# Local attention on TensorE: mask and query products on 64x64 tiles, probability turns as pairs of 128x64 products

**Profiler page.** The page is one execution under the profiler, slowest core; times in us unless marked ns, Lnnn a source line. Parts: engine busy times, 40 slices in busy tenths (PEclk is TensorE's granted clock), DMA queues, the critical chain, the costliest instruction groups (busy, mean ns, idle before and its releaser), DMA issues. The chain is left out here.

```text
span 1271.9 us, 36743 instructions
## 1 busy us (share of the span) xinstructions
PE 1164.0 (92%) x15984; PEld 868.3 (68%) x15984; DVE 762.9 (60%) x1402; ACT 625.0 (49%) x1191; POOL 241.9 (19%) x232
## 2 busy tenths in 40 slices
PE   8999997998887799999879999999999999978776
PEld 5333335876776678777757778777877889866454
DVE  2994115766754577777745656565655655556572
ACT  2997763433677444444444443444344444442361
POOL 3200001760498422222231000000100000003000
PEclk9666998999999799999989999999999999989998
DMA  5910000000000012221127300000000000042002
GB/s 118 130 12 1 1 2 2 5 2 1 2 2 1 24 43 56 55 52 41 30 59 172 76 2 3 10 10 2 2 13 7 2 3 2 2 88 47 1 1 67
DMA packets 63644, 36.40 MB, mean 29 GB/s; under 512 B 31325, under 2 KB 62109, under 8 KB 63485
## 3 DMA queue, kind: packets, MB, share of 16 engines
q1 hardware_dynamic: 63101, 32.99, 12.6%
q10 hardware_dynamic: 384, 1.07, 0.4%
HBM read 22.38 MB, written 2.21 MB: 19 GB/s over the span
## 5 line engine op out<-in xcount | busy, mean ns | idle before, releaser
L1239 PE MATMUL sp_y<-hankel,sp_ut 128*64 128x256 f16 (+1 forms) x1536 | 138.0, 272 | 0.0
L1235 PE MATMUL sp_y<-hankel,sp_late 128*64 128x258 f16 (+1 forms) x1024 | 110.8, 273 | 0.5 <-DMA sp_late<-sp_ut 0.5
L1223 PE MATMUL sp_y<-hankel,sp_ut 128*64 128x512 f16 x768 | 110.8, 380 | 0.0
L1387 DVE TENSOR_TENSOR sp_sums_lo<-sp_y,sp_sums_hi 128x512 bf16<-128x512 f32 x128 | 85.2, 687 | 42.5 <-ACT sp_sums_hi L1351 42.2
L1223 PE MATMUL sp_y<-hankel_sum,sp_ut 128*64 128x512 f16 x768 | 110.6, 380 | 0.0
L1239 PEld LDWEIGHTS sp_y<-hankel,sp_ut 128*64 128x64 f16 x1536 | 96.7, 109 | 0.2
L1351 ACT CAST sp_sums_hi<-sp_y 128x512 f16<-128x512 f32 x128 | 71.8, 588 | 48.8 <-PE sp_y L1239 48.0
L1360 ACT CAST sp_sums_hi<-sp_whole 128x512 f16<-128x512 f32 x64 | 42.9, 671 | 101.4 <-DVE sp_whole L1393 101.4
L1235 PEld LDWEIGHTS sp_y<-hankel,sp_late 128*64 128x64 f16 x1024 | 71.5, 109 | 28.0 <-DMA sp_late<-sp_ut 0.9
L1304 PE MATMUL sp_o<-sp_sums_hi,mix 128*64 128x128 f16 (+2 forms) x1024 | 87.9, 272 | 1.0 <-DVE sp_sums_lo L1396 1.0
L1393 DVE TENSOR_TENSOR sp_whole<-sp_y,sp_shared 128x512 f32<-128x512 f32 x64 | 44.2, 691 | 70.6 <-PE sp_y L1239 70.6
(11 more groups left out here) (384 smaller groups left out, 2786.2 us busy)
## 6 DMA issues: line engine op xcount, KB each, us to landing
hankel<-phi_rows SPq DMA_DIRECT2D x32, 160.0 KB, 3.1
hankel_sum<-phi_rows SPq DMA_DIRECT2D x32, 128.2 KB, 3.3
win_xt<-normed SPq DMA_DIRECT2D x64, 56.0 KB, 2.0
ex_w<-in_L_ffn_weight SPq DMA_DIRECT2D x1, 2080.0 KB
m_plus<-in_L_ffn_M_phi_plus SPq DMA_DIRECT2D x2, 1024.0 KB, 14.0
m_minus<-in_L_ffn_M_phi_minus SPq DMA_DIRECT2D x2, 1024.0 KB, 16.3
sp_late<-sp_ut SPq DMA_DIRECT2D x32, 64.0 KB, 2.1
out<-x SPq DMA_DIRECT2D x8, 256.0 KB, 3.8
```

The costliest lines, as they stand in the source:

```text
L1223: mm = nc.tensor.matmul(out[HALF[a], :, :], ut[g % 2][:, hu, b, s, a, :], table[:, hf, 2 * j:2 * j + 2, lo + 1 - a:lo + 1 - a + SPAN], sta ...
L1235: nc.tensor.matmul(out[HALF[a], :, 0:P + a], late[g % 2][:, piece, b, s, a, :], m.hankel[:, 0, some, 1 - a:CORNER], start=opens and piece ...
L1239: mm = nc.tensor.matmul(out[HALF[a], :, P + a:SPAN], ut[g % 2][:, hu, b, s, a, :], m.hankel[:, hf, some, CORNER:CORNER + P - a], start=Fal ...
L1387: nc.vector.tensor_tensor(summed(sums_lo, b, r), by_parity(y_ps[r]), summed(sums_hi, b, r), ALU.subtract).then_inc(y_c[r], 1)
```

**Timings so far.**

- median of 3 runs: 1279.37 us (1277.97 to 1285.25)
- the profiled execution, its own time: 1273.63 us
- its span: 1271.9 us, 36743 instructions
- granted TensorE clock, mean: 0.946 of full
- TensorE matmul busy: 1164.0 us (92%), 15984 records
- TensorE weight load busy: 868.3 us (68%)
- VectorE, ScalarE, GpSimd busy: 762.9 us (60%), 625.0 us (49%), 241.9 us (19%)

**Reference program.**

```python
    def _L2_attn_setup():
        EMB, HEADS, K = (64, 8, 32)
        ...
        s = 1.0 / np.sqrt(e).astype(np.float32)
        Wq = jax.random.normal(ks[1], (e * h, e), jnp.float32) * s
        Wk = jax.random.normal(ks[2], (e * h, e), jnp.float32) * s
        Wv = jax.random.normal(ks[3], (e * h, e), jnp.float32) * s
        Wu = jax.random.normal(ks[4], (e, h * e), jnp.float32) * (1.0 / np.sqrt(h * e).astype(np.float32))
        bu = jnp.zeros((e,), jnp.float32)
```

```python
q = (Wq_h^T Wk_h) applied to norm(x)[t]          # merged query-key matrix
s = q . norm(x)[t-32 .. t] + mask                # -1e30 outside the window
p = exp(s - max(s)) / sum
x[t] += sum over h of (Wu_h Wv_h) (p @ norm(x)[t-32 .. t]) + bu
```

**Patch.** The query products (contraction over 64 rows, 128 output columns of the array) are each cut in two: 16 products on 64x64 tiles. The mask products go from 2 over 16 rows and 128 array columns to 4 on 64x64 tiles, with the mask and the row selector laid out twice, in the upper and lower 64 partitions, padded with zeros. The 8 transposes of 128x128 become 16 ordinary products with the identity as moving operand, on 128x64 tiles. In the order of the body the tile shapes then change twice a chunk (64x64 for attend, mask and scores and for the queries, 128x64 for output and turns). The constants are made once, on GpSimd, early in the program.

```diff
@@ query
                     for n in range(HP):
-                        for p in range(2):
-                            mm = nc.tensor.matmul(q_ps[:, p, n, :], m.win_qk[HALF[p], n, :], m.pieces[HALF[p], i, WINDOW:PIECE], start=True, stop=True)
+                        for c in range(2):
+                            for p in range(2):
+                                mm = nc.tensor.matmul(q_ps[HALF[c], p, n, :], m.win_qk[HALF[p], n, c * C:(c + 1) * C], m.pieces[HALF[p], i, WINDOW:PIECE],
+                                                      start=True, stop=True)
@@ scores
-                    for r in range(2):
-                        nc.tensor.matmul(corners(s_ps[:, r, 0:NW * KEYS]), m.win_rows[:, :], corners(m.win_mask[:, :]), start=True, stop=True, skip_group_check=True)
+                    for c in range(2):
+                        for r in range(2):
+                            nc.tensor.matmul(corners(s_ps[HALF[c], r, 0:NW * KEYS]), m.win_rows[HALF[r], :], corners(m.win_mask[HALF[r], :]),
+                                             start=True, stop=True, skip_group_check=True)
@@ turn_probs
-                                mm = nc.tensor.transpose(t_ps[:, r, p, jj, :], probs[:, v:v + 2, :].rearrange("p a n -> p (a n)"), m.ident[:, :])
+                                for c in range(2):
+                                    mm = nc.tensor.matmul(t_ps[HALF[c], r, p, jj, :], probs[:, v + c, :], m.ident[:, :], start=True, stop=True)
@@ masks
-        for n in range(NW):
-            nc.gpsimd.tensor_copy(m.win_mask[:, n * KEYS:(n + 1) * KEYS], mask[:, :])
-            nc.gpsimd.tensor_copy(m.win_rows[:, n * SUB:(n + 1) * SUB], m.ident[0:SUB, 0:SUB])
+        nc.gpsimd.memset(m.win_mask[:, :], 0.0).then_inc(mk, 1)
+        nc.gpsimd.memset(m.win_rows[:, :], 0.0).then_inc(mk, 1)
+        pool.wait_ge(mk, 8)
+        for half in range(2):
+            some = slice(half * C, half * C + SUB)
+            nc.gpsimd.tensor_copy(m.win_mask[some, :].rearrange("p (v k) -> p v k", k=KEYS), mask[:, :].rearrange("p (v k) -> p v k", v=1).to_broadcast([SUB, NW, KEYS]))
+            for n in range(C // SUB):
+                nc.gpsimd.tensor_copy(m.win_rows[some, n * SUB:(n + 1) * SUB], m.ident[0:SUB, 0:SUB])
@@ hybrid_program
-        m.win_mask, m.win_rows, m.win_bias = sb("win_maskb", [SUB, NW * KEYS], BF16), sb("win_rows", [SUB, P], BF16), sb("win_bias", [P, 1])
+        m.win_mask, m.win_rows, m.win_bias = sb("win_maskb", [P, NW * KEYS], BF16), sb("win_rows", [P, C], BF16), sb("win_bias", [P, 1])
```

**Estimate beforehand.** The prediction took a loop from TensorE through VectorE and GpSimd to bound each local attention chunk: 6.29 to about 6.8 us, plus 0.5 us times 32, plus 16 us, giving 1295 us, between 1283 and 1308.

**Effect.** New time over old: 1.0159, so slower.

The changed kernel takes 1297.26 us (median of 4 runs, 1293.16 to 1300.06) against 1278.67 us for the kernel before in the same comparison: a ratio of 1.0159, 95% interval 1.0124 to 1.0194. It is 18.6 us, or 1.6%, slower, and the interval leaves out 1. The profiled execution took 1299.36 us, at a mean granted clock of 0.943 against 0.946 before.

What follows compares the result with a forecast made beforehand.

Steps and rivals of the forecast that it cites:

- The turns will be 32 records and take 1.9 to 2.05 us: Local attention, per chunk: 8 transposes (8 records, 1.02 us) become 16 ordinary products, 32 records, an estimated 1.9 to 2.05 us.
- The turns lie on a loop: Local attention: turns, queries, VectorE copy and sum, GpSimd scaling, next turns; 5.68 us, lengthened by 0.9 to 1.0 us.
- The 16 small query products stay near 1.1 us: Local attention queries: smaller products stream the same columns, four at a time instead of two, so the time stays.
- The masks lose 0.2 us, four changes of shape 0.1 us each: Savings per chunk beside the loop, between attend and turn, where TensorE will now wait for GpSimd.
- The wait will swallow most of the stalls: TensorE's wait for GpSimd absorbs most of the 0.6 us stalls in the mean chunk; period 6.29 to about 6.8 us.
- the loop is what the program's time follows: Local attention: the loop through other engines, 5.68 us from turn to turn, carries its added length into the program's time.
- The other way, 1274 us: Strongest faster case: shape changes nearer 0.25 us each, paired turns overlap into 1.5 us, chunk loses 0.15 us; faster had 0.12.

**Why the prediction was right.**

The prediction was 1295 us (1283 to 1308), slower with a chance of 0.75; measured were 1297.26 us. It did not say from what size on a change counts as slower: this one is 1.6%, clear of the noise. The main cause is the length of the turns, the transposes of the probabilities. A transpose of 128x128 f32 leaves one record, the ordinary product with the identity two, and the 8 turns of a chunk went from 1.02 to 1.89 us. With the turns alone changed the kernel took 1295.27 us, 16 us more than before; with all of the change but the turns it took 1279.43 us, no difference from 1279.04; and with the 8 transposes replaced by 8 ordinary products on the very same 128x128 tile, nothing else touched, it took 1297.09 us, 20 us more than the 1276.72 beside it.

Two lengths of a chunk are used below: the undisturbed one, from turns to turns where TensorE shows no stall, and the mean one, from the first to the last query product divided by the 31 distances between them. (The prediction called its 195 us 32 chunks; they are 31 distances, and its 6.29 us is right.) Point by point:

- "The turns will be 32 records and take 1.9 to 2.05 us", read from the 16 records in 1.02 us of the output products, which have the same tile. Measured 1.89 us. This step carried the sum.
- "The turns lie on a loop: turns, queries, VectorE's copy and sum, GpSimd's scaling, next turns; it is 5.68 us long and will grow by 0.9 to 1.0 us." The undisturbed chunk grew from 5.68 to 6.52 us, by 0.84. The 0.87 us of the turns are in it, less 0.03.
- "The 16 small query products stay near 1.1 us." The last of their records ends 1.10 us after the start of the first, but attend, the group behind them, begins after 0.93 us, where it began after 1.10. That 0.17 us is real and lies beside the loop: VectorE's copy of the queries still begins 1.18 us after their start, as against 1.21.
- "The masks lose 0.2 us, four changes of shape 0.1 us each, and none of it counts, as TensorE will wait for GpSimd there." The masks and scores together fell from 1.40 to 1.22 us, the queries gave 0.17, attend 0.03, and the output group, measured where GpSimd's part was halved, went from 1.02 to 0.92: 0.48 us in all, where the prediction had 0.6. With all of the change but the turns, where only these savings act, the undisturbed chunk moved from 5.68 to 5.64 us and the program not at all. The cleanest price of a change of shape is that of the output group and of attend, as their own products are the same in both kernels: 0.10 and 0.03 us. The Trainium skill, TensorEngine Tiling (Array Packing), section Key Properties, says that changing the tiling mode drains TensorE; by that rule a group followed by its own shape should hand over sooner, and the trace agrees, with 0.92 us against 1.02 for the output group.
- "The wait will swallow most of the stalls." Half of them: the mean chunk was 0.61 us above the undisturbed one before (6.29 and 5.68) and 0.32 us after (6.84 and 6.52). That left plus 0.55 us a chunk where plus 0.5 was forecast, and most of the 2 us between forecast and measurement. So a part of the close hit is luck: the loop grew by some 0.1 us a chunk less than forecast, the stalls left over were some 0.15 us more, and the two nearly cancel.
- The step that failed is the one behind the sum, that the loop is what the program's time follows. It holds for undisturbed chunks. But when half of GpSimd's scaling was left out, which made the undisturbed chunk of the changed kernel fall from 6.52 to 5.98 us, the program stayed at 1296.26 us. TensorE's waits for GpSimd had been only 9.2 us in the whole stage; they went, and its stalls grew by about as much (8.7 us, see below). In the kernel before the same cut moved nothing either (1278.68 us). The whole change costs 0.55 us of the mean chunk with all of the scaling and 0.62 us with half of it (6.92 and 6.30), but by different ways: with GpSimd on the path 0.84 us of loop, less 0.29 us of stall time that the wait now hides, and with GpSimd off the path 0.35 us of work on TensorE and 0.27 us of new stalls.
- "The other way, 1274 us: the paired turns overlap into 1.5 us, and a change of shape costs 0.25 us." The pairs took 1.89 us against 1.98 us for whole ordinary products: two half tiles side by side win back only 0.09 us of what two records cost. No change of shape was worth more than 0.17 us.

The stalls themselves can be read from the traces: TensorE waits for its instructions. Here are the two weight loads around one of them, in the changed kernel, and the packet of the instruction queue that began in the window from 513.8 to 515.2 us.

```profile
514.82 0.14 PEld L924 LDWEIGHTS s_ps<-pieces_swapped,queries 64*64 64x64 f32 x1
516.35 0.13 PEld L924 LDWEIGHTS s_ps<-pieces_swapped,queries 64*64 64x64 f32 x1 [1.39 <-issue]
```

```profile
q8 instruction: 1, 0.02, 4.7%
```

That packet has 16,384 bytes and ended at 514.93, 1.42 us before TensorE went on. If one counts all records of TensorE in order (products, weight loads and those of its sequencer), the long stalls of the changed kernel that end at 475.65, 495.89, 516.35, 537.65 and 557.95 us are 1280 records apart, 5 times 256; in the kernel before those from 473.39 to 547.50 us are 1024 apart, 4 times 256. In the eight traces, from 12 us after the first query product to the last one, TensorE pauses 74 times for over 0.7 us between the starts of two records. All 74 pauses stand a multiple of 256 records from the others of their trace, and after all 74 TensorE goes on 1.2 to 1.6 us after the end of a packet of that queue. The stage moved 54 such packets after (0.88 MB) and 43 in the shorter one before (0.70 MB). The Trainium skill, Runtime: NRT & Kernel Launch, section Instruction fetch mechanics, tells of refills in 16 KiB blocks; the packets of this trace have that size, 0.88 MB / 54.

The next table has the pauses at these places in the same stretch, summed, beside the time in which an undisturbed chunk uses up 256 instructions (the undisturbed chunk, times 256, divided by the products and weight loads of a chunk).

| kernel | products and loads a chunk | undisturbed, us | mean, us | 256 of them, us | pauses, us |
|---|---|---|---|---|---|
| before, whole ordinary turns alone | 356 | 6.64 | 6.95 | 4.77 | 6.2 |
| before, paired turns alone | 388 | 6.55 | 6.97 | 4.32 | 10.4 |
| changed, whole ordinary turns | 392 | 6.60 | 6.87 | 4.31 | 9.6 |
| before | 340 | 5.68 | 6.29 | 4.28 | 14.3 |
| before, half of the scaling | 340 | 5.63 | 6.30 | 4.24 | 15.3 |
| changed | 424 | 6.52 | 6.84 | 3.94 | 15.3 |
| changed, transposes put back | 376 | 5.64 | 6.29 | 3.84 | 22.7 |
| changed, half of the scaling | 424 | 5.98 | 6.92 | 3.61 | 24.0 |

So a shorter loop makes TensorE ask for its next instructions sooner, and the pauses grow: from 15.3 to 24.0 us when half of the scaling was left out. The number of instructions alone does not set the mean chunk either. Whole ordinary turns in the changed kernel have 32 instructions fewer a chunk and 5.7 us less of pauses, but an undisturbed chunk of 6.60 in place of 6.52 us and more waiting for GpSimd, and the mean chunk stayed (6.87 and 6.84 us). That the pauses are the wait for instructions is read from where they stand in the traces; no run changed the supply of instructions alone, and why a packet comes late at one place and in time at another stays open.

The Trainium skill, TensorEngine Tiling (Array Packing), section Restrictions, says that column tiling disables the transpose mode for FP32 input. By it a turn into a 64-column tile has to be an ordinary product, as in this change; no run here shows it.

**What to carry to other kernels.**

Before a transpose is turned into an ordinary product with the identity, to fit a tile shape or to pair two tiles, count the records that each leaves for its data type in the trace: here f32 went from one to two and nearly doubled the group (1.02 to 1.89 us), and no saving around it came near that. A change of tile shape was worth 0.03 and 0.10 us where the products stayed the same, and 0.17 us where they were also cut in two, and only counts if the engine behind it is not waiting for another one. And when an engine has a loop and stalls side by side, price a change from the mean distance as well as from the undisturbed one. If the stalls stand at every 256th record, they are the engine's instructions coming late, and shortening the loop may only make room for more of them.

**What the runs showed of the hardware that was not expected.**

- Two f32 products side by side on 128x64 tiles gained almost nothing over one on 128x128: 32 records in 1.89 us against 16 records in 1.98 us for the same data.
- Taking 0.65 us (1.48 to 0.83) off a GpSimd operation that TensorE was seen waiting for changed the undisturbed chunk by 0.54 us and the program by nothing; the stalls of TensorE took its place.
- The stalls are regular, since they come at multiples of 256 TensorE records, 1.2 to 1.6 us after a packet of the instruction queue has ended: before, mostly a chunk of about 7.1 us after two of 5.68 us; after, one of 7.3 to 7.5 us (once 8.4) after two of about 6.5 us, and in the last eleven chunks none over 6.7 us.
